# Window attention over 64 x 64 image windows: output projection and V in 64x64 tiles, the PSUM banks shared anew, and a new order of the tick

## The edit

- The output projection, two matmuls of 128x128 with a block-diagonal weight, becomes eight of 64x64 with 64 columns; V likewise. q and k were in 64x64 tiles already.
- V goes into the q/k banks; the output projection goes beside the scores into the fourth score bank and a fifth one, `side`, which also holds denominators and width modes. The values go into a score bank. One of the two transposed units has a bank of its own (`turn_bank`), the other stays in score bank 0.
- The denominators are computed ahead of the transposes, with a semaphore of their own.
- ScalarE's tick now begins with spreading V and the logarithm, then one exponential, then q/k, then the modes, then the other exponential. VectorE normalises between the first maximum and the first subtraction.
- New waits go with the shared banks: the scores wait for the residual of the tick before; the residual waits for the logarithm of its tick, and as before in ticks 2 and 6 for the modes moved in its tick; V waits for the q/k moved in the tick before; the spreading of V waits for q/k's matmuls.

```diff
-        qk_banks, score_banks = bank("qk_banks", 2), bank("score_banks", 4)
-        value_bank, v_bank = bank("value_bank"), bank("v_bank")
+        proj_banks, turn_bank = bank("proj_banks", 2), bank("turn_bank")
+        mixed_banks = bank("mixed_banks", 5)
+        score_banks, side = mixed_banks[:, 0:4 * 512], mixed_banks[:, 4 * 512:5 * 512]
+        sums, modes_out = side[:, 0:CH * N], side[:, 3 * P:4 * P]
+        value_out = score_banks[:, 512 + CH * N:2 * 512]
+        v_out = proj_banks[:].rearrange("p (b h m) -> p b h m", b=2, m=2 * HD).rearrange("p b (q h u) m -> p b q h u m", q=4, h=2)[:, :, 2]
+        outs = mixed_banks[:].rearrange("p (b n) -> p b n", b=5)[:, 3:5, 2 * P:3 * P]
...
+        def side_read(eng, s, c):
+
+            if live(s, -1, c - 4):
+                wait_item(eng, log_ok, s, -1, NC, c - 3)
+            if c in (2, 6) and live(s, -3):
+                wait_item(eng, y_ok, s, -3, 2, c // 4 + 1)
 
...
+            def project_out(s, c):
+                off, r = ended(c)
+                if not live(s, off):
+                    return
+
+                wait_item(pe, heads_ok, s, off, NC, NC)
+                wait_item(pe, x1_ok, s, off, PS, r)
+                side_read(pe, *before(s, c))
+                for i in range(2):
+                    for half in range(2):
+                        for ab in range(2):
+                            rows = slice(64 * ab, 64 * ab + 64)
+                            tok = heads[rows, (s + off) % 2, 2 * r + i].rearrange("p w j -> p (w j)")[:, 64 * half:64 * half + 64]
+                            last = nc.tensor.matmul(outs[64 * half:64 * half + 64, ab, C * i:C * i + C], tok,
+                                                    w_out[rows, C * ab:C * ab + C], start=True, stop=True)
+                last.then_inc(out_ps, 1)
+
...
+                            o = 512 * ab + P * i
...
-                for q in range(2):
-                    tok = xt[:, (s - 1) % XT, CH * c + 2 * q:CH * c + 2 * q + 2].rearrange("p w n -> p (w n)")
-                    last = nc.tensor.matmul(v_bank[:, (2 + q) * P:(3 + q) * P], tok, w_v[:], start=True, stop=True)
+                wait_item(pe, qk_ok, s, -1, NC, c)
+                for pair in range(CH):
+                    to = 64 * (pair % 2)
+                    for ab in range(2):
+                        rows = slice(64 * ab, 64 * ab + 64)
+                        at = v_out[to:to + 64, ab, :, pair // 2]
+                        last = nc.tensor.matmul(at, xt[rows, (s - 1) % XT, CH * c + pair, :], w_v[rows, :], start=True, stop=True)
                 last.then_inc(v_ps, 1)
 
-            def scores(s, t):
...
+            def residual_read(s, c):
+
+                off, r = ended(c)
+                if live(s, off):
+                    wait_item(pe, x1_ok, s, off, PS, r + 1)
+
+            def scores(s, c):
+                t = c - 2
                 if not live(s, -1, t):
                     return
 
+                residual_read(*before(s, c))
                 wait_item(pe, kh_ok, s, -1, NC, t + 1)
                 wait_item(pe, qk_ok, s, -1, NC, t + 1)
                 wait_item(pe, shift_ok, s, -1, 2 * NC, 2 * t)
-                wait_item(pe, probs_ok, s, -1, NU, UN * (t - 1))
+                wait_item(pe, probs_ok[1], s, -1, NC, t - 1)
...
-            def turn(s, t):
+            def turn(s, t, u):
                 if not live(s, -1, t):
                     return
 
-                wait_item(pe, shift_ok, s, -1, 2 * NC, 2 * t + (3 if live(s, -1, t + 1) else 2))
+                if u == 1:
+                    wait_item(pe, shift_ok, s, -1, 2 * NC, 2 * t + (3 if live(s, -1, t + 1) else 2))
+                else:
+                    wait_item(pe, shift_ok, s, -1, 2 * NC, 2 * t + 1)
+                    wait_item(pe, probs_ok[0], s, -1, NC, t)
+                for twin in range(UP):
+                    for g in range(2):
+                        o = (2 * twin + g) * P
+                        last = nc.tensor.transpose((score_banks if u else turn_bank)[:, o:o + P],
+                                                   shifted[:, t % 2, u, g, twin].rearrange("p h n -> p (h n)"),
+                                                   ident[:])
+                last.then_inc(turn_ps[u], 1)
+
+            def denominators(s, t):
+                if not live(s, -1, t):
+                    return
+
                 for u in range(UN):
-                    wait_item(pe, probs_ok, s, -1, NU, UN * t + u - 1)
-                    for twin in range(UP):
-                        for g in range(2):
-                            o = 512 * u + (2 * twin + g) * P
-                            last = nc.tensor.transpose(score_banks[:, o:o + P],
-                                                       shifted[:, t % 2, u, g, twin].rearrange("p h n -> p (h n)"),
-                                                       ident[:])
-                    last.then_inc(turn_ps, 1)
-
-            def values(s, t):
-                if not live(s, -1, t):
-                    return
-
-                wait_item(pe, probs_ok, s, -1, NU, UN * t + UN)
-                wait_item(pe, vd_ok, s, -1, NC, t + 1)
-                wait_item(pe, heads_ok, s, -1, NC, t)
-
-                for pair in range(CH):
-                    for ab in range(2):
-                        for g in range(2):
-                            o = 64 * ab + 32 * g
-                            nc.tensor.matmul(value_bank[o:o + 32, pair * N:pair * N + N],
-                                             v_diag[:, t % NC, 2 * pair + g, ab].rearrange("p h k -> p (h k)"),
-                                             probs[:, t % 2, ab ^ (pair % 2), pair // 2, g, ab, :], start=True, stop=True)
+                    wait_item(pe, probs_ok[u], s, -1, NC, t + 1)
+                wait_item(pe, log_ok, s, -1, NC, t)
                 for ab in range(2):
                     for g in range(2):
                         o = 64 * ab + 32 * g
                         first = probs[:, t % 2, ab, 0, g, ab, :]
                         other = (1 - 2 * ab) * 4 * P
                         every = bass.AP(first.tensor, first.offset, [list(first.ap[0]), [2 * P, 2], [other, 2], [1, N]])
-                        last = nc.tensor.matmul(value_bank[o:o + 32, CH * N:2 * CH * N],
-                                                ones_diag[:].rearrange("p h k -> p (h k)"), every, start=True, stop=True)
+                        last = nc.tensor.matmul(sums[o:o + 32, :], ones_diag[:].rearrange("p h k -> p (h k)"), every,
+                                                start=True, stop=True)
+                last.then_inc(denom_ps, 1)
+
+            def values(s, t):
+                if not live(s, -1, t):
+                    return
+
+                wait_item(pe, vd_ok, s, -1, NC, t + 1)
+                wait_item(pe, heads_ok, s, -1, NC, t)
+                if live(s, -1, t + 2):
+                    wait_item(pe, shift_ok, s, -1, 2 * NC, 2 * t + 5)
+                for pair in range(CH):
+                    for ab in range(2):
+                        for g in range(2):
+                            o = 64 * ab + 32 * g
+                            last = nc.tensor.matmul(value_out[o:o + 32, pair * N:pair * N + N],
+                                                    v_diag[:, t % NC, ab, pair % 2, pair // 2, g].rearrange("p h k -> p (h k)"),
+                                                    probs[:, t % 2, ab ^ (pair % 2), pair // 2, g, ab, :],
+                                                    start=True, stop=True)
                 last.then_inc(value_ps, 1)
 
...
             def tick(s, c):
-                scores(s, c - 2)
-                if c in (3, 7) and live(s, -3):
-
-                    wait_item(pe, y_ok, s, -3, 2, c // 4 + 1)
+                scores(s, c)
                 project_out(s, c)
                 project_v(s, c)
                 project_qk(s, c)
                 if c in (2, 6):
                     width_transform(s, c // 4)
-                turn(s, c - 3)
+                denominators(s, c - 4)
+                turn(s, c - 3, 1)
+                turn(s, c - 3, 0)
                 values(s, c - 4)
 
 
...
+            def exponentials(s, t, u):
                 if not live(s, -1, t):
                     return
 
-                for u in range(UN):
-                    unit = UN * t + u
-                    wait_item(act, turn_ps, s, -1, NU, unit + 1)
-                    wait_item(act, value_ps, s, -1, NC, t - 1)
-                    nc.scalar.activation(probs[:, t % 2, u].rearrange("p w g a n -> p (w g a n)"), score_banks[:, 512 * u:512 * u + 512], ACT.Exp)\
-                        .then_inc(probs_ok, 1)
-
-            def inverse_sums(s, t):
+                wait_item(act, turn_ps[u], s, -1, NC, t + 1)
+                wait_item(act, value_ps, s, -1, NC, t - 1)
+                nc.scalar.activation(probs[:, t % 2, u].rearrange("p w g a n -> p (w g a n)"),
```

(92 more changed lines are left out.)

35 lines of the change are left out of this document (14 added, 21 removed).

## The computation

```python
x = x.reshape(t * nh * nw, 64, c) + modulator[None]          # 64 tokens a window
qkv = jnp.einsum('bnc,dc->bnd', x, w_qkv) + b_qkv
q, k, v = jnp.split(qkv, 3, axis=-1)                          # 4 heads of 16
attn = jax.nn.softmax(jnp.einsum('bhnd,bhmd->bhnm', q * scale, k), axis=-1)
out = jnp.einsum('bhnm,bhmd->bhnd', attn, v)
out = jnp.einsum('bnc,dc->bnd', out.reshape(B, N, c), w_proj) + b_proj
x = x + L0(_gn(x)); x = x + L1(_gn(x))                        # L1: rfftn, 32 x 17 modes mixed, irfftn
```

## Where the time went without the edit

| What | Value |
|---|---|
| Time of the kernel, three runs | 2919.62 us median (2906.36 to 2957.1) |
| Profiled execution, slowest core | span 2922.7 us |
| Busy over the span | PE 94%, PEld 66%, DVE 69%, ACT 71%, POOL 53% |
| Clock granted to TensorE in pass 2 | 1.00 |
| Ticks in 1000 us of pass 2 (800 to 1800 us) | 212, so 4.72 us each |
| DVE in a tick | maximum 2 x 687 ns, subtraction 2 x 691 ns, normalise 415 ns, residual 417 ns |
| ACT in a tick | spread V 4 x 270 ns, logarithm 384 ns, exponentials 2 x 597 ns, move q/k 688 ns, reciprocal 417 ns; square 614 ns in each second tick, move modes 269 ns in each fourth |
| PE width transform (each fourth tick) | first matmul at 1504.41 us, the next group's first at 1504.99 us |

### One profiled run, no edit

One profiled execution on the slowest core, in us unless ns is written; L12 is line 12 of the kernel. 1 busy time (PEld: TensorE's weight loads), 2 busy tenths in 40 slices (PEclk: granted clock), 3 DMA queues, 4 the chain that ended last, 5 costly groups with the idle time before them and its releaser, 6 DMA issues. The chain is left out here.

```text
span 2922.7 us, 137355 instructions; the slowest of 8 cores (2881.3 to 2922.7 us)
## 1 busy us (share of the span) xinstructions
PE 2744.7 (94%) x57862; PEld 1942.9 (66%) x57862; DVE 2015.1 (69%) x3384; ACT 2067.2 (71%) x5092; POOL 1551.2 (53%) x2052
## 2 busy tenths in 40 slices
PE   8886999999999999999999999999999999997993
PEld 1125777777777777777777777777777777775751
DVE  8984777777777677777677777777777777771272
ACT  5655788787878787877778777777888888871210
POOL 0003566666666666666666666666666666652000
PEclk9997999999999999999999999999999999996565
DMA  9993221111111111111112222222222222215699
GB/s 310 337 308 99 78 93 63 63 63 63 63 63 63 59 58 58 59 51 63 63 63 92 91 91 92 91 92 92 91 91 92 91 92 92 77 47 197 222 323 329
DMA packets 68405, 330.44 MB, mean 113 GB/s; under 512 B 26132, under 2 KB 27028, under 8 KB 31448
## 3 DMA queue, kind: packets, MB, share of 16 engines
q1 hardware_dynamic: 67800, 321.66, 32.5%
HBM read 254.26 MB, written 67.37 MB: 110 GB/s over the span
## 5 line engine op out<-in xcount | busy, mean ns | idle before, releaser
L745 DVE TENSOR_REDUCE peak<-score_banks 128x8 f32<-128x512 f32 x1024 | 703.0, 686 | 617.5 <-PE score_banks L539 617.5
L828 POOL TENSOR_SCALAR k_heads<-qk_sb,b_q,head_mask 128x256 f32<-128x256 f32 x1024 | 557.7, 554 | 627.0 <-ACT qk_sb L693 626.8
L749 DVE TENSOR_TENSOR shifted<-score_banks,peak 128x512 f32<-128x512 f32 x1024 | 708.0, 691 | 35.2
L693 ACT ACTIVATE qk_sb<-qk_banks,b_q 128x512 f32<-128x512 f32 x512 | 352.2, 688 | 433.6 <-PE qk_banks L510 430.9
L555 PE MATMUL score_banks<-ident,shifted 128*128 128x128 f32 x4096 | 563.1, 280 | 12.1 <-issue 7.3
L681 ACT ACTIVATE v_diag<-v_bank 64x128 f32<-64x128 f32 x2048 | 553.0, 270 | 18.1
L655 ACT ACTIVATE probs<-score_banks 128x512 f32<-128x512 f32 x1024 | 553.5, 596 | 14.3 <-PE score_banks L555 13.9
L555 PEld LDWEIGHTS score_banks<-ident,shifted 128*128 128x128 f32 x4096 | 440.0, 141 | 105.1 <-DVE shifted L749 70.2
L852 POOL TENSOR_TENSOR sum_sq<-sum_sq,sq 128x512 f32<-128x512 f32 x256 | 326.2, 1274 | 245.3 <-ACT sq L703 245.3
L861 POOL TENSOR_TENSOR shared<-shared,mod_cur 128x512 f32<-128x512 f32 x256 | 325.3, 1271 | 230.6 <-DVE sum_sq L808 230.6
L539 PEld LDWEIGHTS score_banks<-k_heads,qk_sb 32*64 32x64 f32 x16384 | 242.9, 131 | 237.8 <-issue 226.2
(11 more groups left out here) (122 smaller groups left out, 2295.7 us busy)
## 6 DMA issues: line engine op xcount, KB each, us to landing
p_x<-in_x SPq DMA_DIRECT2D x64, 1024.0 KB, 7.6
shared<-in_x_t SPq DMA_DIRECT2D x64, 1024.0 KB, 5.6
xs<-in_x SPq DMA_DIRECT2D x64, 1024.0 KB, 5.4
x<-xs SPq DMA_DIRECT2D x28, 1024.0 KB, 4.0
room<-in_w_mix SPq DMA_DIRECT2D x6, 2176.0 KB, 14.8
shared<-x SPq DMA_DIRECT2D x8, 1024.0 KB, 21.6
early_w<-x SPq DMA_DIRECT2D x8, 1024.0 KB, 16.6
room<-x SPq DMA_DIRECT2D x8, 1024.0 KB, 15.5
```

The costliest lines, as they stand in the source:

```text
L745: nc.vector.tensor_reduce(peak[:, t % 2, half], rows, axis=AX.X, op=ALU.max).then_inc(peak_ok, 1)
L749: nc.vector.tensor_tensor(shifted[:, t % 2, half].rearrange("p g w h n -> p g (w h) n"), rows, peak[:, t % 2, half].unsqueeze(3).to_broadc ...
L828: last = nc.gpsimd.tensor_scalar(k_heads[:, c % 4, :, :, h, :], qk_sb[:, c % 4, :, 1], b_q[:, 1:2], head_mask[:, h:h + 1], ALU.add, ALU.mult)
```

## A guess before measuring

Rings through VectorE and ScalarE were to bound pass 2: six ticks of 4.35 us and two of 5.9 average 4.74, 4.77 with stalls, against 4.72. Over 512 ticks that adds 25 us: 2945 us, range 2830 to 3040.

## On the chip

Change in run time: +2.9%.

The changed kernel takes 2999.7 us (median of four runs, 2997.7 to 3011.8). Its ratio to the kernel before is 1.029, with a 95% interval of 1.026 to 1.032: slower by 2.9%, some 80 us. All eight cores agree (2969 to 2996 us), and the difference lies in pass 2, which took 77 us longer (last tick at 2717 us on the slowest core, 2640 before).

The account below looks back on a forecast made before the run.

Parts of the forecast that it names:

- likeliest case: Whole kernel: time within 2% of the kernel before, chance 0.40; slower by over 2% had 0.33, faster by over 2% 0.27.
- the projections lose 0.19 us each on TensorE: Pass 2, output projection and V: each falls from 0.54 to an estimated 0.35 us, so TensorE's tick loses 0.38 us.
- rings through VectorE and ScalarE: Pass 2: scores wait for the previous tick's residual through VectorE, 4.2 us; ScalarE's similar ring about 4.2; plain tick 4.35 us.
- the width modes, moved behind an exponential and q/k, hold back the next scores in two of eight ticks: Pass 2, ScalarE: modes moved at 5.25 us after the scores, residual 5.8, next scores 5.9 us.
- stalls stay "small, as now": Pass 2 ticks: small stalls as in the kernel before raise the average tick from 4.74 to 4.77 us.
- The sum: Pass 2: (6 x 4.35 + 2 x 5.9)/8 = 4.74 us a tick, 4.77 with small stalls, against 4.72; +25 us over 512 ticks.
- The 4.72 us: Pass 2 of the kernel before: length taken for a tick, with TensorE setting the pace, busy 2253 of 2300 us.
- strongest rival: Pass 2: long ticks leave slack, cost 5.2 us, plain 4.3; average 4.5, about 2815 us; faster by over 2% had chance 0.27.

## Looking back

### Why the prediction's range held and its likeliest case did not

The prediction gave 2945 us, 25 us above the kernel before and within 2%; it is 2.9% slower. The main cause of the measured outcome is that TensorE's instructions come late: each of its stops of more than 0.25 us that no wait explains ends 0.8 to 1.7 us after a packet of 256 instructions has landed. The change splits two projections into eight small matmuls each, which raises TensorE's records from 216 to 264 a tick, and it asks for them in a shorter tick. A tick here is one step of the pipeline, eight to a round. Ticks in which TensorE stops for more than 0.25 us though it waits for nothing that the profile shows ("issue") rose from 45 of 480 to 101 of 464. With most bulk loads of pass 2 left out in both kernels, the changed one took 2854.9 us and the one before 2857.8 us: the loss was gone. With 12 more small matmuls a tick and nothing else altered, the changed kernel rose to 3270.7 us, and 170 of 415 ticks were paused.

Point by point:

- **That the projections lose 0.19 us each on TensorE: right in kind, too small.** They take 0.28 and 0.23 us where each took 0.54.
- **That rings through VectorE and ScalarE then close the tick: right.** A plain undisturbed tick takes 4.13 us (4.35 forecast). Two chains end together in it: scores, maximum, normalise, subtraction, transposes, values; and scores, VectorE's six operations with the residual, next scores. The wait of the scores for the residual comes from sharing a bank. The page "PSUM — Partial Sum Buffer" of the Trainium skill (Terms) says that TensorE writing and VectorE reading the same bank and quadrant at once is an error; no run here shows it.
- **That the width modes, moved behind an exponential and q/k, hold back the next scores in two of eight ticks: right mechanism, too large.** These are the ticks with the width transform. The forecast was 5.9 us, the trace shows 5.34; counted from the scores the first transposes end at 3.4 us and not at 3.7, and the modes are moved at 4.7 and not at 5.25, though the order was right. With the modes moved right after the logarithm these ticks took 4.32 us, and the kernel 2945.7 us, 1.1% above the one before.
- **That stalls stay "small, as now": wrong, and the step that failed.** Pauses in which no instruction is at hand were put at nothing beyond those of the kernel before. The sum allowed 0.03 us a tick (4.77 for 4.74). What lay above the undisturbed mean was 0.39 us a tick, and 0.15 us in the kernel before. The 4.72 us that I took for its tick was already an average over ticks of 4.35 and 5.04 us and 9 in 100 paused ones. I counted removed columns and never counted added instructions.
- **The sum came near by two errors of opposite sign.** Undisturbed ticks were forecast 0.3 us too long (4.74 against 4.44), the pauses 0.36 us a tick too small, so that the forecast lay only 55 us off: in part luck. At the right undisturbed length alone the kernel would have been some 43 us faster than before (0.08 us in each of 512 ticks); the added pauses took 0.24 us in each, 123 us.
- **The forecast named as its strongest rival ticks of 5.2 us with the width modes, 4.3 us without, and 2815 us.** The undisturbed ticks were near that (5.35 and 4.13), and the time was not, because of the pauses.

The trace of the kernel before held the sign, gaps of TensorE in the middle of a group of matmuls that end in issue:

```profile
1510.48 0.42 PE L572 MATMUL value_bank<-probs,v_diag 128*32 128x64 f32 x14
1511.22 0.44 PE L572 MATMUL value_bank<-probs,v_diag 128*32 128x64 f32 x17 [0.31 <-issue]
```

Where the expected gain went: part into the ring from the moved modes over the residual to the next scores (1.0 us in each fourth tick), the rest and more into pauses. A tick that has been made shorter also asks for the same instructions faster: with that ring taken away, paused ticks rose to 138 of 473. And a long pause costs twice. A stop of 2.00 us at 1485 to 1487 us went with 6.8 us at half the clock, and two starts of scores lay 8.5 us apart in place of 4.13. That this clock goes with the pauses is shown by the changed kernel with most bulk loads left out, in which it stayed at 1.00 though TensorE idled 9% of the time. From 350 to 2550 us the changed kernel's ticks lost some 178 us above their undisturbed length and those before 71, 107 us more. The stops themselves are 71 us of that (107 us in all against 36), and the slower clock and the waits behind a stop share the rest, which no run divides.

What stays open: the trace shows when a block of instructions moves, not when it was asked for. That it queues behind a bulk load is inferred from the stops at the end of loads, from the busy DMA engines ahead of 66 of 101 late blocks, and from the pauses that vanish with the loads. The pauses that are left with few loads and the modes moved early (73 of 487 ticks, at 4.18 us undisturbed) show that there is also a limit at TensorE's own rate of instructions, whose size was not measured.

### What to carry to other kernels

Where TensorE runs many small matmuls back to back, count its instructions a tick as well as its columns: an f32 matmul showed as two matmuls and two weight loads, and a finer tiling that halved the time of two groups raised the instructions by 22%. Before splitting matmuls further, look for idle time in the middle of a group that ends in issue, and see whether a packet of the instruction queue lands shortly before its end and whether bulk DMA runs ahead of it. After moving a buffer into a shared bank, draw each ring of waits through the order of the other engines; a small copy (0.28 us) placed two operations later cost 1.0 us in each tick that had it.

### What the runs showed of the hardware

- TensorE can starve for instructions in straight-line code. At 264 records in an undisturbed tick of 4.44 us (both averages over plain and width ticks) and 74 GB/s of mean DMA traffic, 22 in 100 ticks were paused; at 312 records in 4.54 us, 41 in 100; with the traffic cut to 23 GB/s at 264 records, 6 in 100; at 216 records in 4.52 us, 9 in 100 with full traffic and 1 of 487 with little.
- Its instructions came in packets of 16.4 KB, one for 256 matmuls and weight loads: 96 packets more for 48 records more in each of 512 ticks. TensorE went on 0.8 to 1.7 us after the packet had landed.
- The pauses last from 0.25 us, where the count begins, to 3.9 us (on one core of the changed kernel), and the granted clock was 0.50 for 6.8 us around one of 2.0 us.
- Eight matmuls of 64x64 with 64 columns took 0.23 to 0.28 us as a group, two of 128x128 with 128 columns 0.54 us in the kernel before and 0.64 us where only the output projection was put back whole.
